# Order of VectorE's work in late slots: outputs of second products ahead of casts, inverses and low halves

### Which function is being tuned?

```python
def layer0(x):                         # B, C, T = 8, 512, 1024
    qkv = einsum('oc,bct->bot', qkv_w, group_norm(x, 1e-5)) + qkv_b
    q, k, v = split(qkv.reshape(B * 8, 192, T), 3, axis=1)
    w = softmax(einsum('bct,bcs->bts', q * s, k * s))
    a = einsum('bts,bcs->bct', w, v)
    return x + einsum('oc,bct->bot', proj_w, a) + proj_b

def layer1(x):
    hn = group_norm(x, 1e-6)
    q, k, v = (w @ hn + b for w, b in (q_wb, k_wb, v_wb))
    attn = softmax(einsum('bci,bcj->bij', q, k) * 512 ** -0.5)
    return x + proj_w @ einsum('bcj,bij->bci', v, attn) + proj_b

y = layer1(layer0(x))
```

### What was edited?

In periods that have layer 1, VectorE's list has `outputs` ahead of `z_his`, `invert_sum`, `split_lo` and `invert_sums` in slots 52 to 71 too; before, that order stood in slots 15 to 20 alone. Elsewhere nothing differs, and no instruction is added or removed.

```diff
+OUTPUTS_AT = 52
...
                 def outputs_first(b, s):
 
-                    return has_l1(b) and s - 1 in Z1_AT
+                    return has_l1(b) and (s - 1 in Z1_AT or s >= OUTPUTS_AT)
```

### What does the profiler show before the change?

The page is one execution under the profiler, slowest core; times in us unless marked ns, Lnnn a source line. Parts: engine busy times, 40 slices in busy tenths (PEclk is TensorE's granted clock), DMA queues, the critical chain, the costliest instruction groups (busy, mean ns, idle before and its releaser), DMA issues.

```text
span 2769.4 us, 60044 instructions
## 1 busy us (share of the span) xinstructions
PE 2588.0 (93%) x24704; PEld 1596.0 (58%) x24704; DVE 1848.4 (67%) x3456; ACT 1836.0 (66%) x2585; POOL 1238.5 (45%) x891
## 2 busy tenths in 40 slices
PE   8788899999999999999999999999999999999798
PEld 5455454665556654566545655565655656466546
DVE  4588667766767667675677767676676756776424
ACT  3757678666876678666786668766786667866341
POOL 3503674256632665236641566326652356414330
PEclk9878899999999999999999999999999999999899
DMA  6988897779778997789877897788967889778613
GB/s 197 177 145 177 157 189 142 154 149 190 146 148 160 172 186 137 138 164 180 173 141 156 156 190 147 147 157 178 176 141 138 167 175 177 138 127 155 150 24 77
DMA packets 1324529, 429.28 MB, mean 155 GB/s; under 512 B 1249120, under 2 KB 1297632, under 8 KB 1320800
## 3 DMA queue, kind: packets, MB, share of 16 engines
q1 hardware_dynamic: 1321616, 420.20, 77.5%
q10 hardware_dynamic: 2640, 5.24, 0.5%
HBM read 99.51 MB, written 23.07 MB: 44 GB/s over the span
## 4 chain that ended last, share of the span: by engine, by line
PE 67%; DVE 14%; DMA 7%; ACT 6%; issue 3%; POOL 3%; SPq 0%; ACTq 0%; DVEq 0%
PE work L681 37%; PE work L764 10%; PE scores L716 8%; PE scores L681 8%; DMA probs_t<-probs_hl 6%; DVE small L1050 5%; DVE probs_hl L1072 3%; ACT probs L911 2%; ACT probs_hl L925 2%; DVE work L1112 1%; PE work L870 1%; POOL probs_hl L1382 1%; DVE small L1055 1%; PE work L738 1%; POOL g L1387 1%
## 5 line engine op out<-in xcount | busy, mean ns | idle before, releaser
L911 ACT ACTIVATE probs<-scores,small 128x1024 f32<-128x1024 f32 x576 | 689.5, 1197 | 558.9 <-DVE small L1055 557.6
L1050 DVE TENSOR_REDUCE small<-scores 128x1 f32<-128x1024 f32 x576 | 700.4, 1216 | 459.2 <-PE scores L716 260.7
L1387 POOL TENSOR_TENSOR nat<-staging,nat 128x512 f16<-128x512 f32 x192 | 269.8, 1405 | 690.7 <-ACT nat L947 690.0
L1382 POOL TENSOR_TENSOR probs_hl<-probs,probs_hl 128x1024 f16<-128x1024 f32 x256 | 546.3, 2142 | 59.6 <-ACT probs_hl L925 58.6
L1072 DVE SCALAR_TENSOR_TENSOR probs_hl<-probs,small,probs_hl 128x1024 f16<-128x1024 f32 x320 | 455.3, 1423 | 17.5 <-ACT probs_hl L925 17.5
L716 PE MATMUL scores<-nat 64*128 64x512 f16 x3072 | 387.1, 386 | 33.3 <-ACT probs L911 32.2
L764 PE MATMUL work<-probs_t,nat 128*64 128x256 f16 x6144 | 373.3, 280 | 47.7 <-DMA probs_t<-probs_hl 47.5
L681 PE MATMUL work<-z,wqkv_pair 128*128 128x512 f16 x1536 | 359.6, 387 | 30.7 <-POOL z L1418 21.6
L764 PEld LDWEIGHTS work<-probs_t,nat 128*64 128x64 f16 x6144 | 342.5, 113 | 77.8 <-issue 47.0
L925 ACT ACTIVATE probs_hl<-probs,small 128x1024 f16<-128x1024 f32 x320 | 363.9, 1137 | 30.5 <-DVE small L1068 30.5
L681 PE MATMUL work<-probs_t,att_u 128*128 128x128 f16 x6144 | 355.8, 220 | 13.0 <-ACT staging L944 7.4
(11 more groups left out here) (119 smaller groups left out, 2600.8 us busy)
## 6 DMA issues: line engine op xcount, KB each, us to landing
wide<-w_wide SPq DMA_DIRECT2D x23, 1024.0 KB, 6.1
wide<-x SPq DMA_DIRECT2D x21, 1024.0 KB, 5.8
wqkv_pair<-w_pairs SPq DMA_DIRECT2D x31, 512.0 KB, 5.0
y<-x_z SPq DMA_DIRECT2D x28, 512.0 KB, 3.8
probs_t<-probs_hl SPq DMA_TRANSPOSE x576, 4.5
z_staging<-x SPq DMA_DIRECT2D x32, 256.0 KB, 3.9
wqkv_pair<-w_pairs SPq DMA_DIRECT2D x31, 256.0 KB, 3.9
att_u<-x SPq DMA_DIRECT2D x14, 512.0 KB, 4.8
```

The source lines that it names most:

```text
L911: nc.scalar.activation(probs32[k % P32_SLOTS], scores[:, k % BANKS0, :, :].rearrange("p a t -> p (a t)"), ACT.Exp, bias=exp_bias[:, k % BA ...
L1050: v.tensor_reduce(neg_max[:, k % BANKS0:k % BANKS0 + 1], scores[:, k % BANKS0, :, :], AX.XY, ALU.max, negate=True).then_inc(neg_max_done, 1)
L1382: g.tensor_tensor(probs_lo[k % BOTH_SLOTS], probs32[k % P32_SLOTS], probs_hi[k % BOTH_SLOTS], ALU.subtract).then_inc(lo_by_gpsimd, 1)
L1387: g.tensor_tensor(split_home(piece, 1), stg[:, STAGE_NO[piece] % 2, :], split_home(piece, 0), ALU.subtract).then_inc(split_done, 1)
```

### What were the times without the change?

| | before |
|---|---|
| median of 3 runs | 2767.26 us (2760.95 to 2768.02) |
| profiled execution: its time, its span | 2771.24 us, 2769.4 us |
| TensorE matmul busy | 2588.0 us, 93% |
| VectorE busy | 1848.4 us, 67% |
| ScalarE busy | 1836.0 us, 66% |
| GpSimd busy | 1238.5 us, 45% |
| queue with the transposes, share of 16 DMA engines | 77.5% |
| TensorE waiting for transposed probabilities before L764 | 47.5 us, 25 times |
| TensorE waiting for an exponential before L716 | 32.2 us, 34 times |
| TensorE waiting for GpSimd's low half of z before L681 | 21.6 us, 7 times |

### Did it help?

The kernel now needs 4.2% more time.

| | before | after |
|---|---|---|
| median | 2764.51 us (2760.95 to 2768.02, 4 runs) | 2880.74 us (2878.99 to 2885.44, 4 runs) |
| profiled execution's span | 2769.4 us | 2878.2 us |
| TensorE matmul busy | 2588.0 us, 93% | 2617.7 us, 91% |
| VectorE busy | 1848.4 us, 67% | 1858.4 us, 65% |
| queue with the transposes, share of 16 DMA engines | 77.5% | 74.1% |

The ratio is 1.0422, 95% interval 1.0408 to 1.0437: 116.2 us slower, or 16.6 us for each of the seven full periods on average. TensorE does the same matmuls, yet is busy 29.7 us longer, and the rest is waiting.

A forecast was written before the change was run, and what follows sets the result against it. The prediction took TensorE, 93% busy, to bound the kernel. Three places of 1.28 us made 3.8 us a period, 27 us in seven periods, taken as 25 us after absorption and queueing: 2792 us, range 2768 to 2818.

The forecast's parts named there:

- 3.8 us a period: Sum of the forecast's delays: about three places a period, 1.28 us each.
- A low half late by its own 1.28 us, in the scores of slot 56: Slot 52's low half moves behind the outputs, so the exponential that the already waiting scores need comes 1.28 us later.
- The transposes' queue, taken as 0.7 us: Slot 50's transpose starts about 9 us later in an ordered queue; two more may precede the critical one: perhaps 0.7 us.
- Slot 57, where I looked only at the transposes and found little room: In slot 57 the delayed transpose falls into a queue of seven in 28.32 us, 4.05 us each, with little room.
- Slot 62, taken as 1.28 us: In slot 62, 1.28 us move behind the output, ahead of the cast that ends TensorE's 2.06 us wait for z.
- Seven periods for every term: The 3.8 us a period were counted in seven full periods, giving 27 us.
- Delays partly absorbed by other waits: Of the 27 us, some is absorbed by waits and some added by the queue, leaving 25 us.
- The earlier bank: The layer-0 product's bank comes free some microseconds sooner, but nearly nothing waits for it.
- the rival that I named: Bank and outputs' hand-over matter more than the low half; each period gains 1.5 us: 2757 us; no own chance given.

### Why was the prediction wrong?

I forecast 2792 us, slower by 25, and the kernel took 2880.74, slower by 116. The direction was right, and part of the place: work that VectorE did while TensorE made the layer-1 product now stands behind that product. **The main cause of the measured outcome is that VectorE, whose list runs in order, stands at the layer-1 product (5.5 us of TensorE's time) with ready casts and low halves behind it.** It is shown by one kernel: with all four slots changed but the layer-1 product read last, the time was 2758.75 us against 2765.70 before, so all of the 116 us hang on that. The size was wrong by more than four times, 3.8 us a period in place of some 16. What failed is the pricing: each passed instruction was charged with its own 1.28 us, the casts of z in slot 57 with nothing, and the clock with nothing.

These rows of the kernel before (slots 57 and 58) bear on it:

```profile
1239.11 2.81 PE L764 MATMUL work<-probs_t,nat 128*64 128x256 f16 x48 [1.33 <-DMA probs_t<-probs_hl]
...
1244.46 0.43 DVE L1154 CAST z<-z_staging 128x512 f16<-128x512 f32 x1 [0.56 <-ACT z_staging L974]
...
1247.28 0.67 POOL L1393 TENSOR_TENSOR att_u<-pv_staging,att_u 128x256 f16<-128x256 f32 x1 [3.84 <-DVE pv_staging L1104]
...
1247.91 1.15 POOL L1418 TENSOR_TENSOR z<-z_staging,z 128x512 f16<-128x512 f32 x1
...
1249.17 2.75 PE L681 MATMUL work<-z,wqkv_pair 128*128 128x512 f16 x12 [0.37 <-issue]
```

- **A low half late by its own 1.28 us, in the scores of slot 56:** right. The wait for the exponential grew from 0.95 to 2.15 us, 1.2 us a period.
- **The transposes' queue, taken as 0.7 us:** mis-sized. I had the low half some 9 us late in an ordered queue, but not what that does: the queue stood still, and then sent slot 50's transpose, a weight load, slot 51's and a store ahead of the one that the layer-0 product (`pv0`) of slot 57 needed. That product started 3.24 us later, on top of the 1.2 us. With slot 52 alone changed, where nothing but low half, scales and row maximum moves, the kernel lost 41.5 us, more than I forecast for all slots.
- **Slot 57, where I looked only at the transposes and found little room:** this step failed, as the cast of z's fourth chunk moves too. It had been made at 1244.46, 3 us ahead of the layer-1 output; GpSimd's half of the chunk ended at 1249.06, just ahead of the qkv product of slot 58 at 1249.17, so that product had no slack: its [0.37 <-issue] was a wait for z. Behind the output the chunk comes 3.00 us later. With slot 57 alone changed the kernel lost 30.0 us, and with only the casts late in all four slots 35.5 us.
- **Slot 62, taken as 1.28 us:** the low half's term was right, the cast was left out. The product of slot 65 waited 3.18 us longer. With inverses and low halves behind the outputs and casts ahead it waited 1.20 us longer, with the casts alone behind 2.22 us. Behind the output stand a cast (0.33 us to the next start) and the low half (1.20 us), and the next chunk's cast, now beside GpSimd's low half of the probabilities, took 2.08 us in place of 0.42. With slot 62 alone changed 25.4 us were lost.
- **TensorE's clock, not in the sum at all:** the waits let the granted clock fall to 0.50, and the products behind them cost 5.2 us in the period shown; over the run TensorE's busy time grew by 29.7 us, about a quarter of the loss. A wait of 4.6 us ahead of the layer-0 product of slot 57, with slot 52 alone changed, was followed by 5.33 us for matmuls that took 2.81. The rows that the forecast rested on showed it already: behind the wait of 2.06 us for z the qkv product took 4.45 us, and the same product takes 2.75 us elsewhere.
- **Seven periods for every term:** the casts are in six, which was not seen; period 7 lost 17.3 us without them.
- **Delays partly absorbed by other waits:** true of 1.6 us only, slower matmuls that ran while the transposes were still on the way. The stretch between the layer-0 products of slots 52 and 67 lost 15.8 us.
- **The earlier bank, for which "nearly nothing waits":** right, VectorE had read it in time before. But reading the layer-0 product early also lets GpSimd come to z's chunk earlier, and that is the good half of the change. Read alone ahead, the layer-0 output wins 7.0 us of 2765.70 (0.26%), as TensorE has ended that product before VectorE comes to the casts in slots 57 and 62.

Of the rival that I named, that the earlier bank and the earlier hand-over of outputs matter more than low halves, the hand-over shows in that last kernel, the bank does not, and in the full change it lost to the rest.

Late casts and late low halves both carry the loss: 35.5 us with only casts behind the outputs, 81.8 us with inverses and low halves behind and casts ahead. They add up to 117.3, beside 116.2 for both; that this is so near is not taken as proof that they don't interact. Slots 52, 57 and 62 changed one at a time lost 96.9 us together. Of the 19 us beyond that, some 13 lie behind slot 52 of period 7, where no z is prepared for a next batch; what carries them stays open.

### What carries over to other kernels?

Before an instruction that waits for the engine at the limit is moved ahead in another engine's list, ask for each instruction that it passes when its result is needed: it can become late by the whole wait, and not only by its own length (here a low half of 1.28 us came some 9 us late). Split a group that is moved by when its inputs are there: the layer-0 product was ready and worth reading first, the layer-1 product of the same slot was not. On an in-order queue one late transfer holds all behind it, and a wait of some microseconds on TensorE can be paid again in the clock of what follows.

### What did the runs show of the hardware?

- **Half-rate matmuls behind short gaps.** In the changed kernel the granted clock stood at 0.50 (1.2 GHz) for 5.1 us behind 4.8 us with 1.44 us of work. With slot 57 alone changed the same gap was followed by 4.05 us, not 5.28. It varies inside one kernel too: in the kernel before, the wait of 2.06 us ahead of the qkv product of slot 65 was followed by 4.43 to 4.45 us in three of the six periods that have it, and by 2.76 us in the other three.
- **VectorE and GpSimd hold each other up.** GpSimd's half of a z chunk took 2.12 us beside VectorE's low half (1279.99 above) and 1.15 us where that low half had been made earlier: in the kernel with casts last, the wait of slot 58 was 2.40 in place of 3.38 us for this reason. VectorE's cast took 0.42 us by itself and 2.28 us when it began 0.12 us behind a GpSimd subtraction of 2.12 us, in the profile after:

```profile
1264.91 2.12 POOL L1383 TENSOR_TENSOR probs_hl<-probs,probs_hl 128x1024 f16<-128x1024 f32 x1
1265.03 2.28 DVE L1155 CAST z<-z_staging 128x512 f16<-128x512 f32 x1
```

The Trainium skill, "SBUF — State Buffer", in its terms, states of this pair that the loser "fully blocks" for the whole instruction; the rows agree, as 2.28 us is close to the rest of GpSimd's 2.12 plus the cast's own 0.42.
